# Router logits with the gate weights stationary and 512 tokens moving

**Profile.** How to read it: one execution, slowest core, us unless ns; L and a number is a source line. 1 busy time by engine, 2 the same in 40 slices (tenths; PEclk the granted TensorE clock), 3 DMA queues, 4 the chain that set the end, 5 groups by cost and what they waited for, 6 DMA issues and landing times.

```text
span 1210.5 us, 13483 instructions
## 1 busy us (share of the span) xinstructions
PE 952.3 (79%) x4572; PEld 491.3 (41%) x4572; DVE 810.7 (67%) x1491; ACT 579.5 (48%) x962; POOL 310.9 (26%) x288
## 2 busy tenths in 40 slices
PE   6931555513324899989989998998999899999997
PEld 6931332201212444434444443444444345444443
DVE  5698876737898678597667858766785864843111
ACT  0056798544444654545465454546445434542220
POOL 2005654102302133123213312321331232121120
PEclk9999777756656999999999999999999999999999
DMA  9982653261201001200020020002001001000000
GB/s 332 386 187 89 234 171 108 79 226 37 85 18 35 18 18 43 99 9 7 28 79 1 11 86 10 1 27 79 1 18 44 9 1 53 18 1 27 9 1 35
DMA packets 50388, 82.28 MB, mean 68 GB/s; under 512 B 13909, under 2 KB 15061, under 8 KB 50320
## 3 DMA queue, kind: packets, MB, share of 16 engines
q1 hardware_dynamic: 42512, 68.78, 17.0%
q0 software_dynamic: 7808, 12.64, 3.6%
HBM read 77.15 MB, written 14.71 MB: 76 GB/s over the span
## 4 chain that ended last, share of the span: by engine, by line
PE 28%; DVE 23%; ACT 15%; issue 11%; POOL 1%; DMA 1%; DVEq 0%; ACTq 0%; POOLq 0%; SPq 0%
PE psum L1572 5%; PE psum L1571 5%; PE psum L1570 5%; DVE hidden L1175 4%; PE psum L1554 3%; PE psum L1557 3%; PE psum L1555 3%; PE psum L1590 2%; ACT L1399 2%; DVE sum_v L1134 2%; ACT silu L1399 2%; ACT inverse L1382 2%; DVE shared_u L1192 2%; ACT L1382 1%; DVE shared_factors L1199 1%
## 5 line engine op out<-in xcount | busy, mean ns | idle before, releaser
L1554 PE MATMUL psum<-xh,w_gu_h 128*128 128x512 f16 x704 | 270.6, 384 | 47.1 <-DVE hidden L1175 37.9
L1555 PE MATMUL psum<-xlo,w_gu_h 128*128 128x512 f16 x704 | 270.8, 385 | 0.0
L1074 POOL TENSOR_TENSOR hidden_l<-hidden,hidden_h 128x512 f16<-128x512 f32 x88 | 114.6, 1302 | 393.6 <-ACT hidden_h L1403 393.6
L1557 PE MATMUL psum<-xh,w_gu_l 128*128 128x512 f16 x704 | 185.2, 386 | 0.0
L1175 DVE SCALAR_TENSOR_TENSOR hidden<-psum,kd,silu 128x512 f32<-128x512 f32 x88 | 65.5, 744 | 156.8 <-ACT silu L1399 156.8
L1403 ACT ACTIVATE hidden_h<-hidden 128x512 f16<-128x512 f32 x88 | 55.5, 630 | 198.6 <-DVE hidden L1175 198.6
L1570 PE MATMUL psum<-w_d,hidden_h 128*128 128x512 f16 x352 | 133.4, 379 | 0.0
L1571 PE MATMUL psum<-w_d,hidden_h 128*128 128x512 bf16 x352 | 133.4, 379 | 0.0
L1572 PE MATMUL psum<-w_d,hidden_l 128*128 128x512 f16 x352 | 133.4, 379 | 0.0
L1554 PEld LDWEIGHTS psum<-xh,w_gu_h 128*128 128x128 f16 x704 | 69.5, 99 | 138.8 <-DVE hidden L1175 49.8
L1557 PEld LDWEIGHTS psum<-xh,w_gu_l 128*128 128x128 bf16 x704 | 70.1, 100 | 86.9 <-issue 6.6
(11 more groups left out here) (297 smaller groups left out, 1651.4 us busy)
## 6 DMA issues: line engine op xcount, KB each, us to landing
arena<-in_x SPq DMA_DIRECT2D x8, 1024.0 KB, 14.6
arena<-in_xT SPq DMA_DIRECT2D x8, 1024.0 KB, 14.5
x_ring<-in_x SPq DMA_DIRECT2D x8, 1024.0 KB, 5.6
vT<-in_ctx SPq DMA_DIRECT2D x32, 256.0 KB, 2.7
out<-hidden SPq DMA_DIRECT2D x32, 256.0 KB, 2.0
slot_rows<-arena SPq DMA_DIRECT2D x8, 768.0 KB, 3.7
w_d<-in_Wd SPq DMA_DIRECT2D x6, 512.0 KB, 13.4
w_d<-in_Wg SPq DMA_DIRECT2D x2, 1024.0 KB, 11.1
```

What stands on the lines that cost most here:

```text
L1074: pool.tensor_tensor(hl[:, j, :], h[:, j % 2, :], hh[:, j, :], ALU.subtract).then_inc(hl_ready, 1)
L1554: pe.matmul(bank(2 * b + n), p.w_gu_h[:, k, a], xh[:, k, :], start=(k == 0), stop=False)
L1555: pe.matmul(bank(2 * b + n), p.w_gu_h[:, k, a], xlo[:, k, :], start=False, stop=False)
L1557: mm = pe.matmul(bank(2 * b + n), p.w_gu_l[:, k, a], xh[:, k, :], start=False, stop=(k == KH - 1))
```

**Old kernel.**

| | before |
|---|---|
| median of three runs | 1214.29 us |
| the profiled execution: time, span | 1212.25 us, 1210.5 us |
| TensorE busy (share of the span) | 952.3 us (79%) |
| VectorE busy | 810.7 us (67%) |
| ScalarE busy | 579.5 us (48%) |
| stretch 44 to 50 us: TensorE, VectorE busy; DMA | 6.00 us, 0.38 us; 387 GB/s |
| stretch 56 to 68 us: TensorE, VectorE busy; DMA | 11.21 us, 11.24 us; 256 GB/s |

**Computes.**

```python
x = x + _L0_attn_ref(_layernorm(x, axis=-1), ...)
...
xn = _rmsnorm(xf, gate_norm_w, GATE_EPS)
probs = jax.nn.softmax(xn @ W_gate, axis=-1)          # 8 logits a token
topw, topi = jax.lax.top_k(probs, TOP_K)
...
shared = _mlp(xf, sWg, sWd, sNg, sNd) * jax.nn.sigmoid(xf @ W_shared_gate)   # a ninth
...
x = x + _L0_xattn_ref(16, 256, 512, time_decay, time_first, _layernorm(x, axis=-1), ctx_2048)
x = x + _L0_ffn_ref(_layernorm(x, axis=-1), gate_up_packed, ...)
```

**Change tried.** The gate weights (128x9) become the stationary operand and 512 transposed tokens the moving one, so a round takes four products instead of 16, into nine rows of PSUM. ScalarE copies these rows to SBUF, TensorE turns them back in four transposes of 9x128, and ScalarE copies the result to the logits; the transposes of a round stand behind the products of the round after it. The mean of the weights' columns is subtracted from the gate weights by one VectorE operation before the first round, and the two VectorE operations that subtracted the mean's share from the logits go. The semaphore of the logits counts rounds instead of tiles.

```diff
@@ DVE: choose(n)
-                    dve.wait_ge(logits_done, a.stop)
-                    k(dve.tensor_tensor(offset[:, a, :], wide(mv[:, a, 0], E1),
-                                         col[:, :].unsqueeze(1).to_broadcast([P, w, E1]), ALU.mult))
-                    k(dve.tensor_tensor(u[:, a, :], raw_logits[n][:, :, :], offset[:, a, :], ALU.subtract))
+                    dve.wait_ge(u_ready, a.stop // G)
@@ DVE: order of the work
+                dve.wait_ge(sums_psum, 1)
+                dve.scalar_tensor_tensor(gate_w[:, :, :], col_sums.unsqueeze(1).to_broadcast([P, KH, E1]), -1.0 / H,
+                                         gate_w[:, :, :], ALU.mult, ALU.add).then_inc(gate_ready, 1)
                 statistics(0)
                 scale_factors()
-                dve.wait_ge(sums_psum, 1)
-                dve.tensor_copy(col[:, :], col_sums).then_inc(summed_cols, 1)
@@ SP: load_x(g)
-                    wait(sp, logits_done, (g - XS + 1) * G)
+                    wait(sp, logits_done, g - XS + 1)
@@ ACT
-                root_of(0)
+                def rows_of_logits(g):
+                    act.wait_ge(logits_done, g + 1)
+                    wait(act, turned, g - 1)
+                    act.activation(logT[:, g % 2, :], as_rows[g % 2], ACT.Copy).then_inc(rows_copied, 1)
+
+                def tiles_of_logits(g):
+                    act.wait_ge(turned, g + 1)
+                    act.activation(u[:, g * G:(g + 1) * G, :], as_tiles[g % 2], ACT.Copy).then_inc(u_ready, 1)
+
+                act.wait_ge(const, 2)
+                for g in range(R):
+                    rows_of_logits(g)
+                    if g > 0:
+                        tiles_of_logits(g - 1)
+                    if g * G == CHUNKS[1][0]:
+                        root_of(0)
+                tiles_of_logits(R - 1)
                 root_of(1)
@@ PE
                 def logits(g):
                     pe.wait_ge(xT_in[g % XS], 16 * (g // XS + 1))
-                    for j in range(G):
-                        n = 0 if g * G + j < CHUNKS[0][1] else 1
-                        target = raw_logits[n][:, g * G + j - CHUNKS[n][0], :]
-                        for k in range(KH):
-                            mm = pe.matmul(target, xT_ring[:, g % XS, k, j * P:(j + 1) * P],
-                                           gate_w[:, k, :], start=(k == 0), stop=(k == KH - 1))
-                        mm.then_inc(logits_done, 1)
+                    wait(pe, rows_copied, g - 1)
+                    for k in range(KH):
+                        mm = pe.matmul(as_rows[g % 2], gate_w[:, k, :], xT_ring[:, g % XS, k, :], start=(k == 0),
+                                       stop=(k == KH - 1))
+                    mm.then_inc(logits_done, 1)
+
+                def turn(g):
+                    pe.wait_ge(rows_copied, g + 1)
+                    wait(pe, u_ready, g - 1)
                     for j in range(G):
+                        mm = pe.transpose(as_tiles[g % 2][:, j, :], logT[:, g % 2, j * P:(j + 1) * P], p.idf[0:E1, 0:E1])
+                    mm.then_inc(turned, 1)
...
+                pe.wait_ge(gate_ready, 2)
                 for g in range(R):
                     logits(g)
+                    if g > 0:
+                        turn(g - 1)
+                turn(R - 1)
```

More of the change, by code:

```diff
@@ L261, in build_mixture @@
         u = sb("logits", [P, NT, E1], F32)
-        offset = gain_down[:, :, :].rearrange("p a f -> p (a f)")[:, 0:NT * E1].rearrange("p (n e) -> p n e", e=E1)
         mask = sb("mask", [P, E, NT], BF16)
@@ L284, in build_mixture @@
         gate_n = sb("gate_n", [P, KH], F32)
-        col = sb("col_sums", [P, E1], F32)
         scales = sb("scales", [P, KH * 2 * z.I // P + z.KI * KH], F16)
@@ L291, in build_mixture @@
         made, maxed, step, const = sem("made"), sem("maxed"), sem("step"), sem("const")
-        sums_psum, summed_cols, logits_done = sem("sums_psum"), sem("col_sums_out"), sem("logits_done")
+        sums_psum, logits_done, rows_copied, turned, u_ready = (
+            sem("sums_psum"), sem("logits_done"), sem("logit_rows_copied"), sem("logits_turned"), sem("u_ready"))
         stats_ready, aggregated, squares_ready, roots_ready = (
@@ L314, in build_mixture @@
         bank = lambda b: p.psum[:, b, :]
-        raw_logits = [p.psum[:, b, 0:(a[1] - a[0]) * E1].rearrange("p (n e) -> p n e", e=E1) for a, b in zip(CHUNKS, (7, 5))]
+        as_rows = [p.psum[0:E1, b, :] for b in (0, 1)]
+        as_tiles = [p.psum[:, b, 0:G * E1].rearrange("p (j e) -> p j e", e=E1) for b in (2, 3)]
+        logT = xg[0:E1, RING - 2, 0:2, :].rearrange("p a h -> p (a h)").rearrange("p (a n) -> p a n", a=2)
         col_sums = p.psum[:, 6, 0:E1]
@@ L368, in _ @@
                 sp.wait_ge(stats_ready, NT)
-                sp.wait_ge(logits_done, NT)
+                sp.wait_ge(logits_done, R)
                 for m in range(3, sets.FRONT):
@@ L562, in _ @@
                 dve.wait_ge(const, N_CONST)
-                dve.wait_ge(summed_cols, 1)
                 squares_of(0)
@@ L771, in take_rows @@
                                        scale=f[:, e % 2, 11, j:j + 1]).then_inc(rows_ready, 1)
-                root_of(0)
+                def rows_of_logits(g):
[13 more added lines that the diff above has]
+                tiles_of_logits(R - 1)
                 root_of(1)
                 act.wait_ge(stats_ready, NT)
-                act.wait_ge(logits_done, NT)
+                act.wait_ge(logits_done, R)
                 act.wait_ge(const, N_CONST)
@@ L881, in _ @@
                 pe.matmul(through, onesb[:, :], flat, start=True, stop=True).then_inc(counted, 1)
-                pe.wait_ge(summed_cols, 1)
                 sets.pe_total(pe, 0, set_total(0))
```

**After the run.** New time over old: 0.9973, so close to no change.

The kernel takes 1210.38 us (median of 8 runs, 1209.70 to 1214.52) against 1213.72 us for the kernel before on the same chip: ratio 0.9973, 95% interval 0.9961 to 0.9985, or 3.3 us less. In a second set on another occasion (9 runs) it was 1211.76 against 1214.29 us, ratio 0.9977 (0.9966 to 0.9987). The profiled execution took 1209.84 us, span 1208.1 us.

The account below looks back on a forecast made before the run. VectorE's choice start and the work from there were taken to set the end, with token loads as second limit. An earlier start (1.0 us) and removed operations (0.8 and about 0.5 us) bring 2.3 us: 1212.0 us, between 1208 and 1218.

Parts of the forecast that it names:

- the limit: Router: behind TensorE's work, loads limit the gain; a round's transposed tokens come about 5.7 us apart, 14.5 us from issue to landing.
- The gain at the start of the choice: VectorE's first choice of experts in the router: starts at 52.7 us instead of 53.66, 1.0 us gained.
- TensorE's saved time turns into waiting for loads.: Router products: most of the TensorE time removed becomes waiting for loads; 2.3 us come through to the end.
- The first choice waits for round 6.: Router: round 5's logits are turned back behind round 6's products, so the choice waits for round 6 to land, 47.7 us.
- The sum from there: From round 6's landing (47.7 us): products 3.8 us, four small transposes 0.9, copy about 0.3; choice starts at 52.7 us.
- Two operations fall away at each choice.: VectorE's choices: two operations gone at the first, 0.8 us, and two smaller for the last eight tiles, about 0.5 us.
- The subtraction in the weights hides behind loads.: Gate weights, before the router's rounds: the new subtraction of the mean hides behind loads; no size given.
- The way to slower: Router: TensorE at 0.5 to 0.7 clock, rounds about 7.8 us, choice some 10 us late: 1222 us; slower: 0.23.

**Why the prediction was right, and which of its terms were off.**

The forecast was a small gain, 1212.0 us; measured were 1210.38 us. The direction and the limit were right. The gain at the start of the choice, 1.0 us in the forecast, measured 2.03 us: 0.5 us of the difference is an earlier landing of round 6, 0.6 us the sum of the steps behind it.

**The main cause.** The kernel is faster because VectorE starts the choice of experts 2.03 us earlier (51.63 for 53.66 us) and has 1.38 us less to do in it (two operations of 0.84 us in all at the first choice, two of 0.54 us at the second). From there to the experts VectorE, and behind it ScalarE with the rounding of the weights (from 96.47 us instead of 99.89 us), work almost without a gap, so these 3.41 us reach the experts' first transposes whole: 114.43 for 117.85 us. The time follows that point both ways: with each round's logits turned back at once the experts start at 109.53 us and the kernel takes 7.5 us less than before; with the choice held back for one round more, and everything else of the change kept, they start at 120.79 us and it takes 1.9 us more.

**"TensorE's saved time turns into waiting for loads."** Right for nearly all of it. Products and turning back take 8.73 + 5.30 + 5 x 3.60 + 8 x 0.41 = 35.3 us where the old products took 54.76 us. Of the 19.4 us saved, 2.03 us reach the choice; from round 4 on each round starts with 1.3 to 1.7 us of waiting for its transposed tokens. Their issues hardly moved (round 6 at 32.72 us instead of 33.19 us).

**"The first choice waits for round 6."** Right: round 6 landed at 47.22 us (47.7 us was forecast) and round 5 was turned back behind its products. With each round turned back directly behind its own products the choice started another 4.94 us earlier. The landing itself differs between executions: it was 47.60 us in a second one of the change.

**The sum from there: 3.8 us of products, 0.9 us of turning back, 0.3 us for the copy, 5.0 us in all.** Here the size was off, and one step was missing; measured are 4.41 us (47.22 to 51.63). The products took 3.60 us. Behind them ScalarE first copied the nine rows of round 6 out of PSUM (0.59 us from 50.86 us), a step for which the forecast had no term. The four transposes of round 5 (0.41 us from 50.75 us) ran under this copy and ended before it, so in the trace they are not on the path at all. Then came the copy to the logits, 0.17 us, and the choice at 51.63 us. So products to choice, beyond the products, took 0.81 us, where the forecast had 1.2 us from other steps.

The price of the transposes was wrong too: 0.9 us, from the 214 ns of the old records. Those records are 128 products of two records each, not 256 products, and each stands in a gapless stream of loads of 128 fp32 columns (333 ns in the record of a load). A transpose of 9x128 is one record, its load shows 136 ns, and four take 0.41 us. Products at 3.8 us were close, but by luck: a transpose is one record and a product is two, and the transposes whose 235 ns I used are shorter elsewhere (12 in 1.67 us, so 139 ns, in a row of the last section).

On the loads, the Trainium skill ("TensorE: Matmul & The Clock Gate", section "LDWEIGHTS (loading the stationary operand)") says that a weight load costs by the columns of the stationary operand. The trace agrees in the direction and not in proportion: the record of a load is 333 ns for the products with 128 fp32 columns before, and 91 ns (median) for those with 9 columns after; but 128 fp32 columns show only 136 ns in the small transposes. The page's figure, columns / 1.2 in ns, would give 107 ns for 128 columns and 7.5 ns for 9; here the measured records decide.

**"Two operations fall away at each choice."** Right in size (0.84 and 0.54 us; 0.8 and 0.5 were forecast). They are worth that only together with the turned products: with the mean taken out of the weights alone the products begin 0.5 us later and ScalarE's copy stands where the two operations stood, so the experts start only 0.44 us earlier. With the products turned and the mean still taken out of the logits by VectorE, the experts start 1.90 us earlier. The parts give 2.34 us, both together 3.42 us.

**"The subtraction in the weights hides behind loads."** Right: VectorE starts its first statistics 2 us later (12.78 instead of 10.77 us), and the first step that needed a load, at 19.81 us before, is at 19.95 us.

**The way to slower: TensorE at half its clock between rounds.** It came only in part. The stretches of the trace after (start and end, length, busy time and instructions of PE, PEld, DVE, ACT, POOL, granted clock, DMA share, GB/s):

```profile
26.00:32.00 6.00, 6.00 (x14) 1.24 (x13) 5.54 (x7) 0.67 (x2) 0.00 (x0) 0.72 1.05 387
32.00:38.00 6.00, 4.67 (x15) 1.13 (x14) 5.74 (x7) 0.67 (x2) 0.00 (x0) 1.00 1.05 387
...
44.00:50.00 6.00, 4.35 (x14) 1.06 (x13) 0.00 (x0) 0.67 (x2) 0.00 (x0) 1.00 1.05 386
...
80.00:100.00 20.00, 5.18 (x70) 4.28 (x70) 19.11 (x85) 6.55 (x7) 3.51 (x3) 0.50 0.34 68
```

Round 2, behind 3.37 us of waiting, took 5.30 us, with a clock of 0.72 on average in the stretch from 26 to 32 us; for rounds 3 to 7, up to 56 us, it was 1.00. No backlog built up, so the choice did not start late. The wait just before a round does not decide it alone: with each round turned back at once, round 7 took 5.13 us behind 1.53 us of waiting, while round 6 in the second execution of the change took 3.60 us behind 2.03 us. Where it does strike round 6, as in the run with the choice held back (5.30 us), that round takes 1.7 us more. The Trainium skill (the same page, section "What's actually happening") gives the clock two states, 1.2 and 2.4 GHz, the lower after idling; the 0.50 and 1.00 of these stretches are these two states, and the slow round 2 behind the longest wait agrees. The kernel before does not: it shows 1.00 with TensorE nearly idle, as the last section tells.

**What stays open.** The profile fixes the gain up to the experts. What the times show behind that is blurred: the change gave 3.3 and 2.5 us in two sets, and the products turned with VectorE still taking out the mean 0.6 us (interval from 2.3 us faster to 0.6 us slower) where their experts start 1.90 us earlier. A rival would be that the turned products cost the experts something through a lower clock. The traces speak against a loss that comes each time: from the experts' first transposes to the end of the mixture they show 132.46 us before, and 133.25 and 132.53 us in two executions of the change, at a clock granted between 115 and 250 us of 0.75 before and 0.77 and 0.75 after. The mean clock of the whole execution is lower (0.891 for 0.914), but the stretch from 12 to 115 us, at 0.72 instead of 1.00, accounts for that by itself (103 us x 0.28 is 0.024 of the span). Losses of some tenths of a microsecond, and why the one trace of the products turned with VectorE taking out the mean has 134.65 us there, stay open.

**What to carry to other kernels.**

Shortening an engine that is busy without a gap gains only up to the next limit, so look up when the operands of the last needed round land before counting its busy time as gain. When work is pipelined one round deep to hide a copy, see which consumer then waits for a round that it doesn't need: here the copy cost 0.68 us a round of idle time that was free, and the round of delay 4.9 us. Count records per product before using their mean as a price, and go through the program order of each engine that the consumer waits for: here ScalarE's copy of the next round stood ahead of the one that was needed.

**What was unexpected of the hardware.**

The granted clock of the trace is not always borne out by durations. In the kernel before, the stretch up to the experts stands at 1.00, after the change at about half:

```profile
100.00:120.00 20.00, 2.15 (x10) 2.15 (x11) 17.56 (x40) 19.59 (x19) 16.35 (x13) 1.00 0.36 113
```

```profile
100.00:120.00 20.00, 5.57 (x22) 3.75 (x23) 16.43 (x35) 18.24 (x19) 16.34 (x13) 0.53 0.50 160
```

(The first is the kernel before, the second the change.) Yet the experts' first 12 fp32 transposes take 2.82 us in both, and 12 of the same form later among the experts, in the timeline of TensorE after at a granted clock of 1.00, take less:

```profile
216.70 1.67 PE L886 MATMUL psum<-idf,xg 128*128 128x128 f32 x12
```

So the low clock shown after the router cost the first transposes nothing against the kernel before, and the 1.00 shown there before is not borne out by them.

Executions of one kernel spread more than I had thought: 1210.45 to 1215.81 us for 23 runs of the kernel before. The traces show where lengths can differ: from the experts' first transposes to the end of the mixture it is 132.46 us before, 133.25 and 132.53 us in two executions of the change and 134.65 us with the products turned and VectorE still taking out the mean; what follows the mixture takes 960.2 us before, 960.4 and 960.7 us in the change, and 961.6 us with each round turned back at once, so that this execution gains 6.9 us on the trace before though its experts start 8.3 us earlier.
